# One fused attention and mixture-of-experts layer: a new issue order in the chunk slot, the last chunks' routing one slot earlier, the tile tables between the last feed-forward pieces

**Profiler page.** The page is one execution under the profiler, slowest core; times in us unless marked ns, Lnnn a source line. Parts: engine busy times, 40 slices in busy tenths (PEclk is TensorE's granted clock), DMA queues, the critical chain, the costliest instruction groups (busy, mean ns, idle before and its releaser), DMA issues. The chain is left out here.

```text
span 1068.8 us, 27626 instructions
## 1 busy us (share of the span) xinstructions
PE 928.0 (87%) x7892; PEld 645.2 (60%) x7893; DVE 683.1 (64%) x1876; ACT 563.2 (53%) x1123; POOL 585.9 (55%) x580
## 2 busy tenths in 40 slices
PE   3777999999989989989999898499999999999920
PEld 1445766666766756766667666356666666666610
DVE  4578888787888878788878775334444444444435
ACT  3645666656556656656556543134444444444424
POOL 2353556656666566656556455335555555555447
PEclk9668999999999999999999999799999999999975
DMA  8111312212221222222222121055333333333355
GB/s 296 42 35 61 95 36 80 86 52 84 69 74 58 75 65 72 79 64 69 64 64 80 50 64 29 25 139 116 59 59 56 59 59 59 59 56 58 49 159 177
DMA packets 84532, 80.97 MB, mean 76 GB/s; under 512 B 29168, under 2 KB 77440, under 8 KB 84320
## 3 DMA queue, kind: packets, MB, share of 16 engines
q1 hardware_dynamic: 68768, 61.56, 19.3%
q0 software_dynamic: 15712, 18.76, 10.8%
HBM read 54.06 MB, written 27.30 MB: 76 GB/s over the span
## 5 line engine op out<-in xcount | busy, mean ns | idle before, releaser
L540 PE MATMUL bank<-rT,wF 128*128 128x256 f16 x1536 | 191.4, 278 | 17.9 <-DVE sg L1196 17.4
L540 PE MATMUL bank<-w1s,eT 128*128 x852 | 197.8, 383 | 3.1 <-DVE eT L1529 3.1
L1699 POOL DMA_INDIRECT shared_d<-res,sidx x71 | 112.3, 1582 | 124.0 <-DMA shared_d<-res,sidx 102.4
L540 PEld LDWEIGHTS bank<-rT,wF 128*128 128x128 f16 x1536 | 144.6, 99 | 45.9 <-DVE sg L1196 20.7
L1548 DVE SCALAR_TENSOR_TENSOR eg<-bank,exp_scale,eg 128x512 f32<-128x512 f32 x71 | 53.3, 751 | 170.1 <-PE bank L540 170.1
L540 PEld LDWEIGHTS bank<-w1s,eT 128*128 128x128 f16 x852 | 83.9, 98 | 90.7 <-issue 6.6
L1623 POOL TENSOR_TENSOR rcs<-qk,c 128x1024 f32<-128x1024 f32 x32 | 75.9, 2372 | 88.0 <-ACT qk L998 88.0
L540 PE MATMUL bank<-wA,xT 128*128 128x512 f16 x384 | 105.5, 417 | 13.5 <-ACT qT L980 8.6
L1281 DVE SCALAR_TENSOR_TENSOR sd<-bank,sc,c 128x512 f32<-128x512 f32 x128 | 94.0, 745 | 26.5 <-PE bank L629 26.5
L540 PE MATMUL bank<-w2s,eaT 128*128 x852 | 104.7, 273 | 0.6 <-issue 0.6
L540 PE MATMUL bank<-wF,aT 128*128 128x256 f16 x768 | 92.8, 280 | 6.5 <-DVE aT L1187 6.5
(11 more groups left out here) (201 smaller groups left out, 1690.0 us busy)
## 6 DMA issues: line engine op xcount, KB each, us to landing
stage<-in_L_ffn_w SPq DMA_DIRECT2D x48, 512.0 KB, 3.6
xin<-in_L_attn_x SPq DMA_DIRECT2D x32, 128.0 KB, 2.2
res_d<-x SPq DMA_DIRECT2D x32, 128.0 KB
rows_d<-rows SPq DMA_DIRECT2D x32, 128.0 KB, 1.8
shared_d<-ysh SPq DMA_DIRECT2D x32, 128.0 KB, 1.7
cx<-res_d SPq DMA_DIRECT2D x8, 512.0 KB, 4.6
cs<-shared_d SPq DMA_DIRECT2D x8, 512.0 KB, 6.2
out<-cs SPq DMA_DIRECT2D x8, 512.0 KB, 2.9
```

What stands on the lines that cost most here:

```text
L540: last = nc.tensor.matmul(bank, left, right, start=i == 0, stop=i == len(steps) - 1)
L1699: nc.gpsimd.indirect_dma_start(out=shared_d[:, :], in_=res[k][:, :], in_offset=None, out_offset=bass.IndirectOffsetOnAxis(ap=sidx[k][:, 0: ...
```

**Starting point.**

| | us |
|---|---|
| median of 3 runs | 1066.36 (1065.34 to 1071.8) |
| the profiled execution, its own time | 1070.76 |
| its span | 1068.8 |
| TensorE matmul busy | 928.0 (87%) |
| VectorE busy | 683.1 (64%) |
| GpSimd busy | 585.9 (55%) |
| ScalarE busy | 563.2 (53%) |

**Reference program.**

```python
def attn(x):                                   # x: (8, 512, 256), 16 heads of 16, chunks of 128
    q, k = rotate(silu(x @ Wq)), rotate(silu(x @ Wk)); v = x @ Wv
    for each chunk:                            # S: the running state of a sequence
        o = (q k^T * decay) v + (q * decay_q) S
        S = lam_C * S + (k * decay_k)^T v
    return (group_rmsnorm(o * sigmoid(x @ Wg1 @ Wg2)) * norm_weight) @ Wo

def ffn(x):                                    # 4096 tokens, 8 experts, top 2
    top, index = top_k(x @ router_w, 2); scores = softmax(top)
    for each expert e:                         # on the rows that chose e, sorted by expert
        g, u = split(rows @ w1[e]);  out = (silu(g) * u) @ w2[e]
    return sum_k(out * scores) + (silu(x @ w_gate) * (x @ w_up)) @ w_down

x = x + layernorm(attn(layernorm(x)))
x = x + layernorm(ffn(layernorm(x)))
```

**Modification.** SyncE loads the first four index blocks ahead of the last slot's shared stores. TensorE ranks the `LAST` batch in slot `CHUNKS` and the `SEQS` batch early in slot `CHUNKS + 1`, VectorE allots them in those slots, and GpSimd writes the `LAST` rows at the head of slot `CHUNKS + 1`. Of the four steps of feed-forward work that VectorE has left when the table work begins, two stand between the table instructions; before, two stood ahead of the tables and two behind. The first tile's transpose on TensorE and its copy on ScalarE move into the last slot, the copy ahead of the copies of pieces 8 and 9. In every slot the order of issue on TensorE, ScalarE, VectorE and GpSimd is another; the diff shows TensorE's, and of the others what belongs to the end of the slots.

```diff
@@ -484,7 +484,7 @@
                     for i in ([], [3], [4], [])[c]:
                         load_expert(b, i)
-            run_slots(sp, slot)
+            run_slots(sp, slot, CHUNKS + 2)
             sp.wait_ge(tables_ready, 2)
...
@@ -499,6 +499,7 @@
             for j in range(4):
                 gather_index(j, j)
+            slot(SEQS, 2, {"ffn"})
             sp.wait_ge(x1_out, 16 * CHUNKS)
...
@@ -662,7 +672,13 @@
                                           [wA[:, a, k, h * 2 * D:(h + 1) * 2 * D] for a in range(2)]) for k in range(KT)])\
                         .then_inc(proj_ready, 1)
-                even(0)
+                if "norm" in on:
+                    pe.wait_ge(oT_copied, tt + 1)
+                    if later(tt):
+                        pe.wait_ge(x1_ready, tt)
+                    for k in range(KT):
...
+                    last.then_inc(o_ready, 1)
                 if "project" in on:
                     pe.wait_ge(xs_ready, n + 1)
                     if later(t):
...
-                if "norm" in on:
-                    pe.wait_ge(oT_copied, tt + 1)
-                    if later(tt):
-                        pe.wait_ge(x1_ready, tt)
...
-                    last.then_inc(o_ready, 1)
-                odd(0)
-                even(1)
...
+                odd(0)
+                even(0)
+                even(1)
...
-                if isinstance(t, int) and t == CHUNKS + 1:
-                    pe.wait_ge(decayed, 4 * CHUNKS)
-                    rank(LAST)
                 if "attend" in on:
...
+                even(2)
                 if "route" in on:
...
-                even(3)
-                even(2)
+                if isinstance(t, int) and t == CHUNKS + 1:
+                    pe.wait_ge(ranked, 2 * LAST + 3)
+                    rank(SEQS)
                 if "project" in on:
...
+                if isinstance(t, int) and t == CHUNKS:
+                    pe.wait_ge(decayed, 4 * CHUNKS)
+                    rank(LAST)
...
+                if "norm" in on:
+                    pe.wait_ge(normed, tt + 1)
+                    if "route" in on:
+                        pe.wait_ge(top_found, uu + 1)
...
+                    last.then_inc(nT_ready, 1)
                 odd(2)
...
-                if "norm" in on:
-                    pe.wait_ge(normed, tt + 1)
-                    if "route" in on:
-                        pe.wait_ge(top_found, uu + 1)
...
-                    last.then_inc(nT_ready, 1)
-                if "attend" in on:
                     values(0)
                     scores(2)
-                odd(3)
-                if "project" in on:
-                    if "attend" in on:
-                        pe.wait_ge(kT_copied, t + 1)
-                    projection(1, A2)
...
@@ -781,21 +787,12 @@
                 if "attend" in on:
                     values(1)
                     scores(3)
-                    values(2)
-                odd(4)
-                even(4)
...
-                odd(5)
-                if isinstance(t, int) and t == CHUNKS + 1:
-                    pe.wait_ge(ranked, 2 * LAST + 3)
-                    rank(SEQS)
-                even(5)
+                odd(3)
+                if "project" in on:
+                    if "attend" in on:
+                        pe.wait_ge(kT_copied, t + 1)
+                    projection(1, A2)
                 if "attend" in on:
-                    values(3)
                     if c < CPS - 1:
                         pe.wait_ge(k_decayed, t + 1)
                         pe.wait_ge(v_copied, t + 1)
@@ -804,6 +801,23 @@
...
+                odd(4)
+                if "attend" in on:
+                    values(2)
+                even(3)
+                if "attend" in on:
+                    values(3)
+                even(4)
+                odd(5)
+                even(5)
+                if isinstance(t, int) and t == CHUNKS + 2:
+                    pe.wait_ge(tables_ready, 2)
+                    rows_T(0, 0, 0)
...
@@ -812,18 +826,6 @@
             pe.wait_ge(stage_lo, 3 * EXPERTS)
-            pe.wait_ge(tables_ready, 2)
...
-            rows_T(0, 0, 0)
...
@@ -959,37 +965,44 @@
...
                 even(0)
-                odd(0)
...
+                    xs_rows(*shift(b, c, 2))
+                if isinstance(t, int) and t == CHUNKS + 2:
+                    act.wait_ge(exp_scaled, EXPERTS)
+                    act.wait_ge(tables_ready, 2)
+                    rows_hi(0, 0)
+                odd(3)
                 if isinstance(t, int) and t == 1:
                     set_high(2, 1)
...
+                if "attend" in on:
+                    act.wait_ge(values_done, 4 * t + 4)
+                    if later(t):
+                        act.wait_ge(o_ready, t)
+                    nc.scalar.activation(oT[:, :, :].rearrange("p k t -> p (k t)"), A0[:, 0:D], ACT.Copy).then_inc(oT_copied, 1)
...
-                    expert_sum(c + 1)
+                even(4)
+                odd(5)
+                odd_high(5)
...
+                    set_low(2, 1)
+                if isinstance(t, int) and t == CHUNKS + 1:
+                    allot(SEQS)
+                odd_low(4)
+                odd(4)
+                odd_low(0)
...
+                odd(5)
                 if isinstance(t, int) and t == 2:
...
+                even(5)
+                if isinstance(t, int) and t == CHUNKS:
+                    allot(LAST)
+                odd_low(5)
             run_slots(dve, slot, CHUNKS + 2)
@@ -1486,10 +1487,6 @@
                     unit, _, p = left.pop(0)
                     piece_lo(unit, p)
                     piece(unit, p)
-
-            piece_left()
-            allot(SEQS)
-            piece_left()
...
+            piece_left()
             nc.vector.tensor_scalar(gap[:, :], tiles_f[:, :], -float(P), float(REGION), ALU.mult, ALU.add)
             then(nc.vector.tensor_reduce(until[:, :], tri[:, :, :], axis=X, op=ALU.add))
             then(nc.vector.tensor_tensor(passed_by[:, :, :], k32("iotat").unsqueeze(2).broadcast_to(wide),
                                          until[:, :].unsqueeze(1).broadcast_to(wide), ALU.is_ge))
+            piece_left()
...
+                if isinstance(t, int) and t == 0:
+                    pool.wait_ge(const_in[3], 16)
+                if c < 2 and later(b, 2) and not (isinstance(b, int) and b == SEQS):
+                    for i in ((4, 5), (6, 7))[c]:
+                        store_meta(i)
+                if isinstance(t, int) and t == CHUNKS + 1:
+                    store_last(LAST)
                 if "norm" in on:
...
+                if isinstance(t, int) and t == CHUNKS:
+                    for i in (4, 5, 6, 7):
+                        store_meta(i)
...
             def store_meta(i):
                 nc.gpsimd.indirect_dma_start(out=meta_d[:, :], in_=meta[:, i, :], in_offset=None,
                                              out_offset=bass.IndirectOffsetOnAxis(ap=spot_i[:, i:i + 1], axis=0)).then_inc(meta_out, 16)
-            run_slots(pool, slot, CHUNKS + 2)
-            for rb in (LAST, SEQS):
+            def store_last(rb):
+
                 pool.wait_ge(spots_ready, rb + 2)
+                alone(pool)
                 c0, c1 = batch(rb)
                 for i in range(c0 * TOPK, c1 * TOPK):
                     store_meta(i)
+
+            run_slots(pool, slot, CHUNKS + 2)
+            store_last(SEQS)
```

More of the change, by code:

```diff
@@ L594, in piece, with rows_T @@
                 last.then_inc(piece_ready, 1)
+            def rows_T(j, i, m):
+                pe.wait_ge(gathered[i % 4], 16 * (m + i // 4 + 1))
+                if not isinstance(j, int) or j:
+                    pe.wait_ge(eT_lo, j)
+                for k in range(KT):
+                    last = nc.tensor.transpose(A5[:, k * P:(k + 1) * P], got[i % 4][:, k * P:(k + 1) * P], ident)
+                last.then_inc(eT_ready, 1)
             def slot(b, c, on):
@@ L663, in projection @@
                         .then_inc(proj_ready, 1)
-                even(0)
+                if "norm" in on:
+                    pe.wait_ge(oT_copied, tt + 1)
+                    if later(tt):
+                        pe.wait_ge(x1_ready, tt)
+                    for k in range(KT):
+                        last = nc.tensor.transpose(A5[:, k * P:(k + 1) * P], oT[:, k, :], ident)
+                    last.then_inc(o_ready, 1)
                 if "project" in on:
@@ L749, in slot @@
                     last_odd.then_inc(scores_ready, 1)
+                if "norm" in on:
+                    pe.wait_ge(normed, tt + 1)
+                    if "route" in on:
+                        pe.wait_ge(top_found, uu + 1)
+                    for k in range(KT):
+                        last = nc.tensor.transpose(A5[:, k * P:(k + 1) * P], y[:, k * P:(k + 1) * P], ident)
+                    last.then_inc(nT_ready, 1)
                 odd(2)
@@ L806, in slot @@
                         last.then_inc(update_ready, 1)
```

(89 more changed lines are left out.)

149 lines of the change are left out of this document (54 added, 95 removed).

**After the run.** The kernel now needs 4.4% less time.

The changed kernel took 1022.04 us, the median of its four runs, against 1067.26 us of the kernel before beside it. One of the four, at 2336.08 us, took more than twice as long as the others, for a cause that no row shows, and is left out from here on: the other three have a median of 1020.79 us (1018.91 to 1023.29), 46.5 us less than before, a ratio of 0.956 with an interval of 0.951 to 0.961. The profiled execution after took 1018.91 us, 1.9 us under that median; that of before stood 3.5 us over its own. So the two traces differ by more (span 1068.8 to 1017.1, 51.7 us) than the medians do.

What follows compares the result with a forecast made beforehand. The prediction took TensorE as the bound, busy 93.72 of 100 us in the steady slots and on the path after the end waits. It summed 1066.4 - 11 (end) - 4 (slots) = 1051 us, range 1033 to 1064.

Steps and rivals of the forecast that it cites:

- The end of the slots: Where TensorE waits twice in a row around the down-projections: shorter waits and a faster first product, together about 11 us.
- TensorE's first wait: End of the slots, 6.54 us idle while VectorE finishes the tables before the last feed-forward steps: about 3 us to go.
- the second: End of the slots, 7.56 us idle for the first gathered rows: gather runs under the down-projections, some 6 us to go.
- the first tile's product: Behind the two waits, 5.06 us against 2.76 for a later one: shorter waits give 2 us back.
- The slots: Steady slots: feed-forward pieces fill TensorE's waits for copies and VectorE's score work moves forward, a net 4 us.
- the removed waits can come back elsewhere: Steady slots: the reason given for a wide margin on both sides of the net 4 us.
- a perfect order could return at most 6.3%: Steady slots: TensorE busy 93.72 of 100 us, so at most some 30 us from 160 to 640 us.

**Why the prediction fell short: the slots gave some 35 us, not 4.**

The main cause: the new order in the slots, as a whole. The end of the slots, put alone into the kernel before, gave 9.4 to 12.5 of the 46.5 us; the remaining 34 to 37 us belong to the slots, and between the first and the last chunk the profiled pair differs by 37.3 us. By the trace some 22 us of it lie in the slot with c = 2 (c is the number of the chunk in its sequence, 0 to 3), where TensorE's wait of 2.3 us on VectorE's piece results and the slow matmuls behind it are gone, and some 13 in that with c = 3. The share of the slots is a difference of measured times; within them one part was measured by itself: with the order of the slot with c = 2 put back, the changed kernel took 1032.78 instead of 1020.79 us, 12 us more (14 by the ratios to the kernel before).

**The end of the slots: right.** The prediction counted 3 us of TensorE's first wait there (for the feed-forward steps behind the tables), 6 of the second (for the gathered rows) and 2 us of the first tile's product, together 11. The trace shows 2.0 (6.54 to 4.50), 7.6 (7.56 to none) and 2.3 (5.06 to 2.76), all of it on the path: from the end of that product to the end of the span 369.3 us became 370.1. That the sum fits so well is in part luck, since the first term was 1 us too large and the second 1.6 too small; the mechanism is the one that was forecast. It hangs on one move that the prediction did not name: put alone into the kernel before, the end took 1059.42 us with GpSimd's last four index-row stores of sequence 7 at the end of their slot, and 1055.57 with them early, as the change has them.

**The slots: the term that failed.** The prediction counted "a net 4 us" for the new order in the slots; it was some 34 to 37. Three steps led there.

First, TensorE's largest wait from 160 to 640 us, 16.0 us on VectorE's piece results, was not counted as gone, because "the removed waits can come back elsewhere". In the new order it went whole and the next largest wait is 4.7 us. The caution was right for single moves. In the kernel before, with VectorE's product of one piece moved ahead of its `allot`, that wait fell from 16.0 to 1.2 us and one of 24.4 us on `qd`, another result of VectorE, took its place: 1086.85 us. With GpSimd's index-row stores moved to the head of the slot the kernel before took 1056.23 us, 9 to 12 less; with TensorE's and VectorE's part of the slot with c = 2 on top 1064.42, with a new wait of 9.3 us on ScalarE's square sum; with the square sum earlier too 1056.63, with 9.5 us on ScalarE's copy `oT`; with that copy earlier too 1059.09, with 8.1 us on VectorE's `rT`. The new order moves the parts of all four engines together, and no wait of TensorE from 160 to 600 us totals over 4.7 us.

Second, the clock behind a wait was given no term. With c = 2 in the kernel before, TensorE stood for 2.3 us; in three of the five steady slots that were compared (225, 377 and 531 us, not 301 and 454) the granted clock then fell for a time to the lower of its two levels (1.2 and 2.4 GHz), and the next 18 matmuls took 4.45 to 4.67 us instead of 2.93, and the slot 20.3 to 20.5 us instead of 19.4 or 19.5. After, there is no such wait and no 10 us window under 1.00 from 100 to 600 us. Over the stretch from 160 to 560 us the windows of before lack some 5 us of full clock (10 us each at 0.83, 0.92, 0.91 and 0.83, all others at 1.00).

Third, "TensorE is busy 93.72 of 100 us there, so a perfect order could return at most 6.3%" took busy time as fixed. It fell by 28.8 us for the same 7892 matmuls. In the steady slots the time per matmul fell by 6.6%, more than half of it as busy time (99.5 to 95.6 ns), while TensorE still stands idle 4.1% of the time. The clock explains about a third of that busy time (5 us over 3749 matmuls are 1.4 of the 3.9 ns). For the rest there is an argument from the rows only: a group that follows another directly begins before the other's modelled end (in the changed kernel, a group at 339.88 us that lasts 1.47 has the next begin at 341.19), and a wait, or one more change between kinds of work, takes that overlap away: two `values` groups in a row took 0.64 us, apart 0.43 each. That TensorE's matmul busy share is not a good measure of how close a kernel is to its roofline, because pipelined instructions look smaller in a trace, is also what the Trainium skill says (Perfetto Trace Analysis, Identifying the Most-Contended Engine); this trace agrees that busy time is no fixed measure of the work, with 928.0 and 899.2 us for the same 7892 matmuls.

**What stays open.** Which moves hold the remaining 20 to 25 us of the slots' gain was not isolated; neither the 13 us with c = 3 nor the two thirds of the busy time that the clock leaves over have a run of their own. The kernels that approached the new order step by step lacked much of TensorE's, VectorE's and ScalarE's order. GpSimd's stores at the head of the slot are not among the moves that count: put back to the end of the slot, they left the changed kernel at 0.959 of the time before (1018.02 us). One further candidate, VectorE's stalls beside GpSimd (below), was not tried by itself, and the rows leave it little. Counting what VectorE's instructions in the slots lasted beyond the shortest of their kind, where that was over 0.25 us, it was 15.6 us before, 13 to 28 us in the other kernels with the old order and 2.4 in the changed one. But 10.6 of the 15.6 us lie in the slot with c = 1, in which TensorE hardly stood idle:

```profile
278.08:297.61 19.53, 19.48 (x207) 14.96 (x205) 16.38 (x44) 12.41 (x28) 11.16 (x12) 1.00 0.18 55
```

That slot became only 0.4 us shorter. What is left of the stalls, 4.6 us with c = 3 and 0.4 with c = 2, is 5 us beside the 35 that these two slots gained.

**What to carry to other kernels.**

Where four engines issue in fixed orders, a wait of the busiest engine is the end of a chain through the others: move one link and the wait shows up at the next (16.0 us on one, then 24.4, 9.3, 9.5 or 8.1 on another), so judge a move by the whole time and not by the wait that was aimed at; of the orders that were run, only the reorder of all engines' parts together gave the 34 to 37 us. Price a wait of TensorE with what the clock does behind it, and compare matmuls per microsecond rather than busy shares: 6.6% came out of slots that looked 92 to 94% busy. A move that gains in one order (GpSimd's stores at the head of the slot, 9 to 12 us) can be worth nothing in another, so measure it again there.

**What the runs showed of the hardware that was not expected.**

VectorE stalls beside GpSimd. A timeline of the kernel before, two GpSimd instructions and the VectorE instruction that ran beside each:

```profile
186.62 2.91 POOL L1613 TENSOR_TENSOR small<-small,c 128x16 f32<-128x16 f32 x1
...
188.29 0.42 DVE L1187 TENSOR_TENSOR aT<-sg,aT 128x256 f16<-128x256 f32 x1
...
207.16 2.35 POOL L1623 TENSOR_TENSOR rcs<-qk,c 128x1024 f32<-128x1024 f32 x1 [1.47 <-ACT qk L998]
...
207.26 2.52 DVE L1187 TENSOR_TENSOR aT<-sg,aT 128x256 f16<-128x256 f32 x1
```

The same instruction takes 0.42 us beside GpSimd's power on 128x16 and 2.52 beside its product on 128x1024; it ends 0.27 us after that product does. Over the whole kernel its line by source (min/median/max ns) reads, before and then after:

```profile
L1187 DVE TENSOR_TENSOR aT<-sg,aT x128: 408/418/2525, 97.2 to 676.8; 128x256 f16<-128x256 f32 x128
```

```profile
L1187 DVE TENSOR_TENSOR aT<-sg,aT x128: 411/416/631, 92.8 to 635.3; 128x256 f16<-128x256 f32 x128
```

The new order keeps it clear of the product. In the kernel with the product of one piece moved ahead of `allot`, even an instruction on 128x1 (0.16 us in the kernel before) took 2.23 us that way, and TensorE waited 4.24 us for VectorE behind it. That a VectorE instruction with two SBUF inputs and a GpSimd instruction that reads SBUF exclude each other for the whole instruction is stated by the Trainium skill (SBUF — State Buffer, Who interferes with whom). These rows agree for the product; for the power, which has two inputs as well, they show no block.

The clock did not fall after every wait of one length: in the kernel before, with c = 2, it stayed at the upper level after waits of 2.28 and 2.27 us and fell after 2.30, 2.33 and 2.24 us. With the stores at the head of the slot in the kernel before, or the order of the slot with c = 2 put back in the changed kernel, the wait left at the same place is 1.04 to 1.18 us long, and the twelve matmuls behind it took 1.48 or 1.49 us, the full pace, in the slots that were compared.
